# A fused attention and mixture-of-experts block on one core: inverse sums spread by transfers, router weights written behind the rows, and an output projection from high and low parts

## The chip, the cores and the metric

The kernel runs on one core of a Trainium2 chip. The metric is the device time of one execution in microseconds (us). The core has five engines that take their instructions in order: PE (matmul, with PEld for its weight loads), DVE, ACT, POOL and SP; SP issues most of the DMAs. L12 is line 12 of the kernel.

## The reference

For eight batches of 256 tokens of width 256, a modulated layer norm feeds attention with 32 query heads, 8 key and value heads of width 64, a sliding window and a sink logit; its output is projected, gated and added. A second modulated norm feeds 64 experts, six chosen a token, and a shared expert.

```python
q, k = rope(h @ Wq + bq) * SCALE, rope(h @ Wk + bk) * SCALE
probs = softmax(concat([where(window, q @ k.T, -1e9), sinks]))[..., :-1]
x = x + ga * (einsum('buqd,uqm->bqm', probs @ v, Wo) + bo)
h = layernorm(x) * (1 + cb) + sb
scores = sigmoid(h @ gate_w)                       # 64 experts in 8 groups, 4 groups kept
ids = top_k(masked(scores + bias), 6)
w = 2.5 * scores[ids] / sum(scores[ids])
out = (silu(rows @ w_gate) * (rows @ w_up)) @ w_down   # per expert, up to 48 rows (CAP) a batch
x = x + gb * (segment_sum(out * w) + silu(h @ ws_gate) * (h @ ws_up) @ ws_down)
```

## The kernel before

**Attention** is a loop of 66 steps n over 64 units of work: batch and group of heads are b, l = divmod(n - 2, 8). It is a software pipeline. In step n, PE makes scores(n) (4 mask products and 48 more), turns probabilities P0 and P1 of unit n - 1 (`turn_probs`, L1337), projects Q of unit n + 2 as 12 products of high and low f32r parts (`project`, L1289), turns P2 and P3, projects unit n - 2 out (`project_out`, L1372: 8 f32 products of heads_t with wo), turns the widened inverse sums of unit n - 1 (`turn_inverse`, L1363: 4 transposes) and multiplies probabilities with values (`values`, L1349). Where l is 4 or more (and batches follow) a second projection makes K and V of the next batch. All turned units go through two PSUM banks (tb0 and tb1) in the order that `step_units` (L141) writes down; a unit claims the bank that has been longest out of use and waits until its previous contents are drained.

ACT in step n widens the inverse sums (`widen_inverse`, L639, 128x8 to 128x512), copies P0 and P1 out of their banks (`turned_probs`, L604), computes the exponentials of the first head, copies P2 and P3, computes the other exponentials and the sink's, copies the turned sums out (`sums_out`, L652) and takes the high part of the rope (L637). At l=1 `norm2_scale` (L667) stands before the copies and at l=2 `router_out` (L683).

DVE in step n forms values, the inverse sums of unit n - 1 (`inverse_sums`, L821), multiplies the product of unit n - 2 with its sums (`heads_out`, L829), computes two pairs of row maxima (L802, L808), the ropes' products (L791), and between them parts of the second norm and of the routing of the batch before, by l: the choice at l=4, slots and scatter indices at l=5 (L1030, L1047), the weights of the chosen experts at l=6 (`route_weights`, L1063), and at l=1 and l=2 `route_match` (L1091), which finds a token's weight for each of its six slots into slot_weight. POOL adds ropes and scatters the rows to their experts' slots in xbuf. A row in xbuf has 256 values and 16 for slots and token (ROW = 272). SP loads gates, clears xbuf and ybuf from a block of zeros, and at the end of attention loads the first experts' weights.

**Experts** run in 16 chunks of four experts after the last batch's routing: rows are loaded, turned, multiplied with gate and up, and the products with w_down are copied out by ACT and scattered by POOL into ybuf, one row for each token and rank. **The combine** gathers a batch's six rows a token: for four ranks PE multiplies with a diagonal of the slot's weight, which ACT builds (L1787: 8 copies a batch), and DVE adds the other two ranks with their weights, multiplies with the gate and adds x.

## Time and profile before

| | us |
|---|---|
| median of 3 runs | 903.36 (898.71 to 904.38) |
| the profiled execution | 897.51, its span 895.7 |
| busy: PE, PEld | 828.4 (92%), 688.8 |
| busy: DVE, ACT, POOL | 670.5, 591.1, 398.2 |
| start, before the first scores | 0 to 26 |
| attention's steps | 26 to 738 |
| routing of the last batch | 738 to 775.6 |
| experts | 775.6 to 841.4 |
| combine | 841.4 to 895.7 |

The stretches are cut by hand on the timeline. A busy share says little by itself here: the engines are in order and pass work round a ring in each step, so the rows that count are those of single steps, with what ended each wait.

### The profile page before, as it was taken

Reading aid. Unit: us, or ns where it says so; the run is one execution under the profiler, and the core shown is the slowest. Engines: PE = TensorE matmul, PEld = TensorE weight load, DVE = VectorE, ACT = ScalarE, POOL = GpSimd, SP = SyncE. Lnnn points to the kernel's source line nnn. Section 1 sums busy time; section 2 is a strip of 40 time slices with the busy share of each in tenths; the row PEclk is TensorE's granted clock in tenths of the full one; section 3 lists DMA queues with packets and bytes.
Section 4 is the critical chain, followed back from the end, with each engine's and each line's share of the span. In section 5 each row is a group of like instructions: output and inputs, shape, how many; then the busy total and the mean of one; then the engine's idle time right before and its main releaser. Section 6 shows DMA issues by size and latency. Waiting matters only on the chain. (4 is left out here: it accounts for less than half of the span.)

```text
span 895.7 us, 22501 instructions
## 1 busy us (share of the span) xinstructions
PE 828.4 (92%) x8495; PEld 688.8 (77%) x8495; DVE 670.5 (75%) x1871; ACT 591.1 (66%) x1798; POOL 398.2 (44%) x358
## 2 busy tenths in 40 slices
PE   8899999999999999999999999999999988599375
PEld 7787888888788878887888788878887768477163
DVE  4786566887888788878887888788878748377055
ACT  3588667866786678677967796779677741045342
POOL 3644332366336633663457346724672442146300
PEclk9799999999999999999999999999999999899699
DMA  8812030204020301120001000100020379592485
GB/s 308 278 42 72 1 95 2 72 21 127 15 67 30 78 21 53 46 59 2 2 4 27 1 2 4 27 2 2 3 27 2 128 210 326 132 269 72 170 305 205
DMA packets 51403, 74.11 MB, mean 83 GB/s; under 512 B 10675, under 2 KB 43811, under 8 KB 51168
## 3 DMA queue, kind: packets, MB, share of 16 engines
q1 hardware_dynamic: 38400, 61.69, 21.1%
q10 hardware_dynamic: 7088, 6.88, 3.8%
q0 software_dynamic: 5808, 4.09, 1.6%
q8 instruction: 69, 1.13, 0.5%
q14 instruction: 38, 0.31, 0.1%
HBM read 50.49 MB, written 34.66 MB: 95 GB/s over the span
## 5 line engine op out<-in xcount | busy, mean ns | idle before, releaser
L660 ACT ACTIVATE probs<-sc,neg_max 128x256 f32<-128x256 f32 x512 | 236.6, 492 | 6.1 <-DVE neg_max L812 5.5
L604 ACT ACTIVATE probs_t<-tb 128x512 f32<-128x512 f32 x256 | 139.6, 594 | 101.6 <-PE tb L1345 100.3
L518 POOL TENSOR_TENSOR rope_a<-rope_a,rope_b 128x512 f32<-128x512 f32 x80 | 103.1, 1289 | 224.0 <-DVE rope_b L799 224.0
L805 DVE TENSOR_REDUCE row_max<-sc 128x4 f32<-128x1024 f32 x128 | 156.0, 1219 | 35.3 <-PE sc L1333 35.3
L1345 PE MATMUL tb<-ident,probs 128*128 128x128 f32 x1024 | 139.2, 277 | 9.5 <-issue 5.5
L1345 PEld LDWEIGHTS tb<-ident,probs 128*128 128x128 f32 x1024 | 111.9, 141 | 22.5 <-issue 13.7
L1359 PE MATMUL tb<-probs_t,v 128*64 128x256 f32 x1024 | 124.6, 385 | 0.0
L1382 PE MATMUL op<-wo,heads_t 128*128 128x256 f32 x512 | 122.2, 382 | 0.8 <-DVE heads_t L835 0.8
L205 POOL TENSOR_TENSOR q_t<-rope_a,q_t 128x512 fp32r<-128x512 f32 x64 | 82.7, 1292 | 89.4 <-ACT q_t L637 89.3
L660 ACT ACTIVATION_READ_ACCUMULATOR probs<-sc,neg_max 128x1 f32 x512 | 115.5, 226 | 0.0
L1333 PE MATMUL sc<-k_t,q_t 32*128 32x256 f32 x3072 | 110.8, 289 | 0.0
L525 POOL DMA_INDIRECT expert_rows_in<-h,scatter_index x89 | 87.3, 981 | 47.9 <-DVEq L1061 24.8
L1333 PEld LDWEIGHTS sc<-k_t,q_t 32*128 32x128 f32 x3072 | 97.8, 188 | 13.9 <-issue 13.9
L1382 PEld LDWEIGHTS op<-wo,heads_t 128*128 128x128 f32 x512 | 93.1, 192 | 11.5 <-DVE heads_t L835 1.2
L1306 PE MATMUL pj<-ht_hi,w_hi 128*128 128x256 f32 x312 | 95.7, 307 | 3.9 <-DVE rope_b L799 1.9
L1359 PEld LDWEIGHTS tb<-probs_t,v 128*64 128x64 f32 x1024 | 67.8, 136 | 39.7 <-issue 12.0
L1306 PE MATMUL pj<-ht_lo,w_hi 128*128 128x256 f32 x312 | 88.3, 283 | 0.0
L1306 PE MATMUL pj<-ht_hi,w_lo 128*128 128x256 f32 x312 | 88.2, 283 | 0.0
L799 DVE SCALAR_TENSOR_TENSOR rope_a<-pj,bias,cos 128x256 f32<-128x256 f32 x156 | 74.7, 479 | 16.7 <-PE pj L1306 16.4
L799 DVE SCALAR_TENSOR_TENSOR rope_b<-pj,bias,sin 128x256 f32<-128x256 f32 x156 | 74.1, 475 | 0.0
L642 ACT ACTIVATE inv_wide<-inv_sum 128x512 f32<-128x512 f32 x64 | 41.7, 652 | 44.5 <-DVE inv_sum L827 44.5
L1306 PEld LDWEIGHTS pj<-ht_hi,w_hi 128*128 128x128 f32 x312 | 59.3, 190 | 8.0 <-issue 5.9
(207 smaller groups left out, 1436.5 us busy)
## 6 DMA issues: line engine op xcount, KB each, us to landing
expert_rows_out<-zero SPq DMA_DIRECT2D x8, 1536.0 KB, 6.5
w_gate_up<-in_w_gate_up SPq DMA_DIRECT2D x16, 768.0 KB, 9.8
gathered<-expert_rows_out SPq DMA_DIRECT2D x8, 1536.0 KB, 8.6
w_down<-in_w_down SPq DMA_DIRECT2D x16, 384.0 KB, 12.6
expert_rows_in<-zero SPq DMA_DIRECT2D x1, 3264.0 KB, 12.9
mod_b<-modulation ACTq DMA_DIRECT2D x8, 384.0 KB, 6.5
rows<-expert_rows_in SPq DMA_DIRECT2D x13, 192.0 KB, 9.0
w_raw<-in_wqkv SPq DMA_DIRECT2D x8, 256.0 KB, 8.4
```

What stands on the lines that cost most here:

```text
L205: return dve_or_pool.tensor_tensor(lo, full, hi.bitcast(F32), ALU.subtract)
L518: nc.gpsimd.tensor_tensor(rope_a[:, job.par], rope_a[:, job.par], rope_b[:, job.par], ALU.add).then_inc(roped, 1)
L525: nc.gpsimd.indirect_dma_start(xbuf, bass.IndirectOffsetOnAxis(ap=scatter_index[:, i, j:j + 1], axis=0), h2[:, b % 2, i], None, bounds_che ...
L604: nc.scalar.activation(dst, tb[bank][:, :], ACT.Copy).then_inc(drained[bank], 1)
L660: nc.scalar.activation(probs[:, par, i, h], sc[:, h, i], ACT.Exp, bias=neg_max[:, par, i, h:h + 1], accum_out=row_sum[:, par, i, h:h + 1]) ...
L799: nc.vector.scalar_tensor_tensor(out, unit_bank(job)[:, e * S:(e + 1) * S], k["bias"][:, job.u, e:e + 1], table, ALU.add, ALU.mult).then_i ...
L805: nc.vector.tensor_reduce(row_max[:, par, :, heads].rearrange("p i h -> p h i"), sc[:, heads], AX.X, ALU.max)\
L1306: last = nc.tensor.matmul(unit_bank(job)[:, e * S:(e + 1) * S], lhs, rhs, start=(j == 0), stop=(j == len(terms) - 1))
L1333: last = nc.tensor.matmul(sc[:, h, i], q_t[at, par, qp, e, i * P:(i + 1) * P], k_t[at, g, kp, e], start=False, stop=(e == 1 and qp == 1), ...
L1345: last = nc.tensor.transpose(tb[bank][:, j * S + i * P:j * S + (i + 1) * P], probs[:, par, i, h, j * P:(j + 1) * P], ident[:])
L1359: last = nc.tensor.matmul(out[c * D:(c + 1) * D, m], v[:, g, j, h * D:(h + 1) * D], probs_t[:, h, j], start=(j == 0 and m == 0), stop=(j = ...
L1382: last = nc.tensor.matmul(op[:, i], heads_t[:, m, i * P:(i + 1) * P], k["wo"][:, s * 2 + m], start=(s == 0 and i == 0 and m == 0), stop=(s ...
```

## The change

**Inverse sums.** They are no longer widened by ACT, turned by PE and copied by ACT. PE turns the 128x8 sums themselves (`turn_sums`), DVE copies the 8x128 result to SBUF (`turned_sums`), and SP issues eight DMAs a step (`spread_inverse`), each of which reads one row of 128 sums and writes it to 64 partitions of sums_t. `heads_out` waits for them. The order of units in the turn banks changes with it.

**Output projection.** wo is split once into wo_hi (ACT) and wo_lo (POOL), one eighth a step in steps 1 to 8; heads_t is split a step into heads_hi (ACT, at the start of its step) and heads_lo (DVE), and PE makes 12 f32r products for 8 f32 ones.

**Router weights.** Each row in xbuf has two tails of 16 + 32 values with the weights of all 64 experts (ROW = 352, and the clear of xbuf grows from 3264 to 4224 KB). `route_match` and slot_weight go; `route_weights` moves from l=6 to l=5, ahead of the slots. The experts load 192 bytes a row of tail after a memset, ACT scales each output row by its weight as it copies it out, in two instructions for one, and the combine's diagonals go: PE multiplies with the identity and DVE adds without weights.

The core of the diff:

```diff
-        names += [f"P{h}" for h in range(R)] + ["SUMS", HEADS_UNIT]
+        names += ["P0", "P1", "SUMS", "P2", "P3", HEADS_UNIT]
...
+            def spread_inverse(n):
+
+                await_drained(sp, n + 1, "SUMS")
+                if n > 0:
+                    sp.wait_ge(heads_done, n)
+                for row in range(R * NT):
+                    c, at = row // R, row % R * P
+                    sp.dma_start(sums_t[c * D:(c + 1) * D, at:at + P].unsqueeze(1),
+                                 inv_t[row:row + 1].unsqueeze(1).to_broadcast((1, D, P))).then_inc(sums_in, 16)
+
...
+            def out_weights_low(s):
+                pool.wait_ge(wo_hi_done, s + 1)
+                split(nc.gpsimd, k["wo_hi"][:, 2 * s:2 * s + 2], k["wo_lo"][:, 2 * s:2 * s + 2], k["wo"][:, 2 * s:2 * s + 2])\
+                    .then_inc(wo_lo_done, 1)
...
-            def widen_inverse(n, par):
-
-                act.wait_ge(inv_done, n + 1)
-                nc.scalar.activation(inv_wide[:], inv_sum[:, par].unsqueeze(3).to_broadcast((P, NT, R, D)),
-                                     ACT.Copy).then_inc(inv_wide_done, 1)
+            def heads_high(n):
+                act.wait_ge(heads_done, n + 1)
+                if n > 0:
+                    act.wait_ge(op_done, n)
+                nc.scalar.activation(heads_hi[:], heads_t[:], ACT.Copy).then_inc(heads_hi_done, 1)
+
...
-            def sums_out(n):
-                if n > 0:
-                    act.wait_ge(heads_done, n)
-                copy_out(n + 1, "SUMS", sums_t[:])
-
...
-                if exists(n - 1):
-                    widen_inverse(n - 1, 1 - par)
+                if exists(n - 2):
+                    heads_high(n - 2)
...
+            def turned_sums(n):
+                bank = await_full(dve, n + 1, "SUMS")
+                nc.vector.tensor_copy(inv_t[:], tb[bank][0:R * NT, 0:P]).then_inc(drained[bank], 1)
 
             def heads_out(n):
 
                 product = await_full(dve, n + 1, HEADS_UNIT)
-                await_drained(dve, n + 1, "SUMS")
+                dve.wait_ge(sums_in, 16 * R * NT * (n + 1))
                 if n > 0:
-                    dve.wait_ge(op_done, n)
+                    dve.wait_ge(heads_lo_done, n)
                 nc.vector.tensor_tensor(heads_t[:].rearrange("p m s -> p (m s)"), tb[product][:], sums_t[:], ALU.mult)\
                     .then_inc(heads_done, 1)
 
+            def heads_low(n):
+                dve.wait_ge(heads_hi_done, n + 1)
+                split(nc.vector, heads_hi[:], heads_lo[:], heads_t[:]).then_inc(heads_lo_done, 1)
...
+            def route_weights(fb):
+
+                if fb > 1:
+                    dve.wait_ge(scattered, 16 * NT * K * (fb - 1))
+                pick(nc.vector.tensor_tensor(weight[:], sg[:, :, 0:E], sel[:], ALU.mult))
                 pick.ready()
-                if part == 0:
+                pick(nc.vector.tensor_reduce(wsum[:], weight[:], AX.X, ALU.add))
+                pick.ready()
+                pick(nc.vector.reciprocal(wsum[:], wsum[:]))
+                pick.ready()
+                pick(*[nc.vector.scalar_tensor_tensor(tails(fb)[:, :, q, META:],
+                                                      weight[:].rearrange("p i (e q) -> p q i e", q=2)[:, q], ROUTE_SCALE,
+                                                      wsum[:].unsqueeze(2).to_broadcast((P, NT, E // 2)),
+                                                      ALU.mult, ALU.mult) for q in range(2)])
...
+                    route_weights(fb)
                     route_slots(fb, 0)
...
-                if l == 6:
-                    for part in range(5):
-                        route_weights(fb, part)
...
+                    if pair == 0 and exists(n - 1):
+                        turned_sums(n - 1)
+                    if pair == 0 and exists(n - 2):
+                        heads_low(n - 2)
...
-            def turn_inverse(n):
-                pe.wait_ge(inv_wide_done, n + 1)
+            def turn_sums(n, par):
+
+                pe.wait_ge(inv_done, n + 1)
+                if tickets.after_values[n + 1, "SUMS"]:
+                    pe.wait_ge(heads_done, n)
                 bank = claim(n + 1, "SUMS")
-                for m in range(2):
-                    for i in range(NT):
-                        last = nc.tensor.transpose(tb[bank][:, m * S + i * P:m * S + (i + 1) * P],
-                                                   inv_wide[:, i, 2 * m:2 * m + 2].rearrange("p h d -> p (h d)"), ident[:])
-                last.then_inc(filled[bank], 1)
+                nc.tensor.transpose(tb[bank][0:R * NT, 0:P], inv_sum[:, par], ident[:]).then_inc(filled[bank], 1)
 
             def project_out(n, s, nb):
...
+                pe.wait_ge(heads_lo_done, n + 1)
+                if n < HKV:
+                    pe.wait_ge(wo_lo_done, n + 1)
...
-                        last = nc.tensor.matmul(op[:, i], heads_t[:, m, i * P:(i + 1) * P], k["wo"][:, s * 2 + m],
-                                                start=(s == 0 and i == 0 and m == 0),
-                                                stop=(s == HKV - 1 and m == 1), skip_group_check=True)
+                        rows = slice(i * P, (i + 1) * P)
+                        terms = ((heads_hi, k["wo_hi"]), (heads_hi, k["wo_lo"]), (heads_lo, k["wo_hi"]))
+                        for j, (a, w) in enumerate(terms):
+                            last = nc.tensor.matmul(op[:, i], a[:, m, rows], w[:, s * 2 + m],
+                                                    start=(s == 0 and i == 0 and m == 0 and j == 0),
+                                                    stop=(s == HKV - 1 and m == 1 and j == 2), skip_group_check=True)
...
+                    turn_sums(n - 1, 1 - par)
...
+            sp.wait_ge(meta_zeroed, 1)
...
-                nc.scalar.activation(out_rows[:, a % OUTS].rearrange("s p m -> s (p m)"), pd[a % 2][:], ACT.Copy)\
-                    .then_inc(out_done, 1)
+                if a == 0:
+                    act.wait_ge(early["meta_in"], 32)
+                for pair in range(CHUNK // 2):
+                    at = a * (CHUNK // 2) + pair
+                    nc.scalar.activation(out_rows[:, a % OUTS, pair], pd[a % 2][:, pair * M:(pair + 1) * M], ACT.Copy,
+                                         scale=meta[:, at, META + at:META + at + 1]).then_inc(out_done, 1)
...
-                        last = nc.tensor.matmul(bank[:, n * M:(n + 1) * M], diag[:, s % 2, n, j], gathered[:, s % GATHERS, n, j],
+                        last = nc.tensor.matmul(bank[:, n * M:(n + 1) * M], ident[:], gathered[:, s % GATHERS, n, j],
...
-                    for n in range(NT):
-                        so_far = pg[par][:, n * M:(n + 1) * M] if j == RANKS_PE else total[:, par, n]
-                        nc.vector.scalar_tensor_tensor(total[:, par, n], gathered[:, g, n, j],
-                                                       slot_weight[:, b * NT + n, j:j + 1], so_far,
-                                                       ALU.mult, ALU.add).then_inc(combine_step, 1)
-                    steps += NT
+                    so_far = pg[par][:].rearrange("p (n m) -> p n m", n=NT) if j == RANKS_PE else total[:, par]
+                    nc.vector.tensor_tensor(total[:, par], so_far, gathered[:, g, :, j], ALU.add).then_inc(combine_step, 1)
+                    steps += 1
```

What this moves, as the programs of the engines have it. PE, step 36, before: P0, P1, then the projection of Q, P3 (P2 alike), the output projection, the turn of the sums and the values, the first row of each. The waits name semaphores: drained0 and drained1 tell that a bank is free, probs_done counts exponentials, heads_done heads_t.

```order
L1345 MATMUL tb<-ident,probs 128x128 [waits drained1,probs_done]
...
L1345 MATMUL tb<-ident,probs 128x128 [waits drained0,heads_done,probs_done]
...
L1306 MATMUL pj<-ht_hi,w_hi 128x256 [waits pj_read,ht_ready]
...
L1345 MATMUL tb<-ident,probs 128x128 [waits drained0,probs_done]
...
L1382 MATMUL op<-wo,heads_t 128x256 [waits heads_done]
...
L1368 MATMUL tb<-ident,inv_wide 128x128 [waits drained1,inv_wide_done]
...
L1359 MATMUL tb<-probs_t,v 64x256 [waits drained0,drained1]
```

And in the change:

```order
L1371 MATMUL tb<-ident,probs 128x128 [waits drained1,probs_done]
...
L1371 MATMUL tb<-ident,probs 128x128 [waits drained0,heads_done,probs_done]
...
L1395 MATMUL tb<-ident,inv_sum 8x128 [waits drained1,inv_done]
L1332 MATMUL pj<-ht_hi,w_hi 128x256 [waits pj_read,ht_ready]
...
L1371 MATMUL tb<-ident,probs 128x128 [waits drained0,probs_done]
...
L1371 MATMUL tb<-ident,probs 128x128 [waits drained1,probs_done]
...
L1411 MATMUL op<-wo_hi,heads_hi 128x256 [waits heads_lo_done]
```

The turn of the sums stands ahead of the projection, and it claims bank 1, which P0 has filled a few rows before.

ACT, step 35 (l=1), before, from the widening to the copies of P0 and P1:

```order
L642 ACTIVATE inv_wide<-inv_sum 128x512 [waits inv_done]
L673 ACTIVATE h<-x,nmr,y 128x256 [waits scattered,norm_step]
L673 ACTIVATE h<-x,nmr,y 128x256
L604 ACTIVATE probs_t<-tb 128x512 [waits filled1]
L604 ACTIVATE probs_t<-tb 128x512 [waits filled0]
```

And in the change:

```order
L669 ACTIVATE heads_hi<-heads_t 128x512 [waits op_done,heads_done]
L700 ACTIVATE h<-x,nmr,y 128x256 [waits scattered,norm_step]
L700 ACTIVATE h<-x,nmr,y 128x256
L630 ACTIVATE probs_t<-tb 128x512 [waits filled1]
L630 ACTIVATE probs_t<-tb 128x512 [waits filled0]
```

The instruction at the head of ACT's step now waits for heads_t of unit n - 2 in place of the inverse sums of unit n - 1.

DVE, a step with l=5 and the start of the next (l=6), in the change:

```order
L1107 TENSOR_TENSOR weight<-sg,sel 128x128 [waits scattered]
L1109 TENSOR_REDUCE wsum<-weight 128x2 [waits route_step]
L1111 RECIPROCAL wsum<-wsum 128x2 [waits route_step]
L1113 SCALAR_TENSOR_TENSOR h<-weight,wsum 128x2x32 [waits route_step]
L1113 SCALAR_TENSOR_TENSOR h<-weight,wsum 128x2x32
L1069 SCALAR_TENSOR_TENSOR valid<-pos,sel 128x128 [waits drained1]
...
L866 TENSOR_TENSOR heads_t<-tb,sums_t 128x512 [waits heads_lo_done,sums_in,filled1]
L832 TENSOR_REDUCE row_max<-sc 128x2x2 [waits scores_done]
L839 SCALAR_TENSOR_TENSOR neg_max<-row_max,neg_sink 128x2x2 [waits row_max_done]
L858 COPY inv_t<-tb 8x128 [waits filled0]
L210 TENSOR_TENSOR heads_lo<-heads_t,heads_hi 128x512 [waits heads_hi_done]
```

The five rows ahead of `valid` stood a step later, behind the ropes of l=6 (L1066 to L1075 of the kernel before), and the last two rows are new between the first and the second row maxima.

## Rows read from the trace of the kernel before

**Rows 1.** Stretches: start:end, length, PE, PEld, DVE, ACT, POOL busy; PE clock, DMA, GB/s
```profile
131.80:738.00 606.20, 591.22 (x6337) 492.68 (x6336) 496.15 (x1393) 452.53 (x1398) 299.86 (x265) 1.00 0.14 38
...
728.60:732.00 3.40, 3.34 (x12) 2.64 (x11) 0.30 (x2) 1.52 (x3) 2.79 (x3) 0.50 0.83 193
```

**Rows 2.** PE's timeline of step 36: start, length, line, operation, count [idle before]
```profile
419.85 0.60 PE L1325 MATMUL sc<-mask_b,ident_b 128*128 128x256 bf16 x4
...
422.85 0.37 PE L1306 MATMUL pj<-ht_hi,w_hi 128*128 128x256 f32 x1
...
424.37 1.03 PE L1345 MATMUL tb<-ident,probs 128*128 128x128 f32 x8
425.25 1.89 PE L1382 MATMUL op<-wo,heads_t 128*128 128x256 f32 x8
426.97 0.60 PE L1368 MATMUL tb<-ident,inv_wide 128*128 128x128 f32 x4
427.50 1.95 PE L1359 MATMUL tb<-probs_t,v 128*64 128x256 f32 x16
429.38 0.28 PE L1325 MATMUL sc<-mask_b,ident_b 128*128 128x256 bf16 x1
```

**Rows 3.** The same step's timelines of ACT and of DVE
```profile
422.70 1.08 ACT L604 ACTIVATE probs_t<-tb 128x512 f32<-128x512 f32 x2 [1.66 <-PE tb L1345]
...
422.13 1.23 DVE L805 TENSOR_REDUCE row_max<-sc 128x4 f32<-128x1024 f32 x1 [0.70 <-PE sc L1333]
```

**Rows 4.** Step 35 (l=1): the timelines of PE and of ACT
```profile
409.77 0.37 PE L1306 MATMUL pj<-ht_hi,w_hi 128*128 128x256 f32 x1
...
412.00 1.11 PE L1345 MATMUL tb<-ident,probs 128*128 128x128 f32 x8 [0.55 <-ACT probs_t L604]
...
410.28 1.09 ACT L673 ACTIVATE h<-x,nmr,y 128x256 f32<-128x256 f32 x2 [1.26 <-DVE nmr L966]
411.28 1.06 ACT L604 ACTIVATE probs_t<-tb 128x512 f32<-128x512 f32 x2
```

**Rows 5.** A step with l=6: the timelines of PE and of DVE
```profile
466.35 0.63 PE L1345 MATMUL tb<-ident,probs 128*128 128x128 f32 x4 [0.61 <-issue]
466.74 0.36 PE L1306 MATMUL pj<-ht_hi,w_hi 128*128 128x256 f32 x1
...
465.57 0.68 DVE L835 TENSOR_TENSOR heads_t<-tb,sums_t 128x512 f32<-128x512 f32 x1
```

**Rows 6.** Groups by line: count | busy us, mean ns of one | idle before
```profile
L642 ACT ACTIVATE inv_wide<-inv_sum 128x512 f32<-128x512 f32 x64 | 41.7, 652 | 44.5 <-DVE inv_sum L827 44.5
...
L205 DVE TENSOR_TENSOR ht_lo<-ht_full,ht_hi 128x512 fp32r<-128x512 f32 x8 | 5.4, 681 | 0.0
```

**Rows 7.** DVE's timeline of that l=6 step, the routing weights
```profile
470.61 0.28 DVE L1066 TENSOR_TENSOR weight<-sg,sel 128x128 f32<-128x128 f32 x1
...
471.45 0.75 DVE L1072 SCALAR_TENSOR_TENSOR weight<-weight,wsum 128x128 f32<-128x128 f32 x1
```

**Rows 8.** PE's timeline near the end of attention
```profile
727.66 2.49 PE L1345 MATMUL tb<-ident,probs 128*128 128x128 f32 x12 [2.20 <-issue]
```

**Rows 9.** DMA: one queue, issues with their landings, and SP's queue
```profile
q1 hardware_dynamic: 38400, 61.69, 21.1%
...
expert_rows_in<-zero SPq DMA_DIRECT2D x1, 3264.0 KB, 12.9
mod_b<-modulation ACTq DMA_DIRECT2D x8, 384.0 KB, 6.5
...
modulation<-mod_t SPq DMA_DIRECT2D x1, 48.0 KB, 1.5
...
36.93 5.96 SPq L444 DMA_DIRECT2D gate_a<-modulation  x1
...
707.71 0.43 SPq L1569 DMA_DIRECT2D w_gate_up<-in_w_gate_up  x1
```

**Rows 10.** PE's timeline of the combine
```profile
859.75 3.69 PE L1732 MATMUL pg<-gathered,diag 128*128 128x256 f32 x16 [3.01 <-ACT diag L1787]
```

More of the change, by code:

```diff
@@ L42 @@
 SLOTS = E * CAP
-ROW = M + 16
+META = 16
+TAIL = META + E // 2
+ROW = M + 2 * TAIL
 ROUTE_SCALE = 2.5
@@ L163, in build @@
         ident = sb("ident", [P, P])
-        slot_weight = sb("slot_weight", [P, B * NT, K])
         early = dict(
-            rows=sb("rows", [HALF, ROWS, 2, M]), rows_in=[ctx.enter_context(nc.semaphore(f"rows_in{i}")) for i in range(ROWS)],
-            meta=sb("meta", [P, E // 2, ROW - M]), meta_in=ctx.enter_context(nc.semaphore("meta_in")))
+            rows_in=[ctx.enter_context(nc.semaphore(f"rows_in{i}")) for i in range(ROWS)],
+            meta_in=ctx.enter_context(nc.semaphore("meta_in")))
         with ExitStack() as c:
@@ L242, in attention @@
         heads_t = sb("heads_t", [P, 2, S])
+        heads_hi = sb("heads_hi", [P, 2, S], F32R)
+        heads_lo = sb("heads_lo", [P, 2, S], F32R)
         attention_end = nc.sbuf_base
-        more_expert_weights(nc, w, attention_end)
+        more_expert_weights(nc, w, attention_end - ROWS_BYTES)
+        early["rows"] = nc.alloc_sbuf_tensor_at("rows", [HALF, ROWS, 2, M], F32, offset=w["at"])
         row_max = sb("row_max", [P, 2, NT, R])
@@ L581, in start @@
                     weights_lo(u)
-                nc.gpsimd.memset(early["meta"][:], 0.0)
             def end():
@@ L1089, in count_scatters @@
                 nc.vector.tensor_copy(n_scatters[:], counts_f[:]).then_inc(scatters_counted, 1)
-            def route_match(fb, i):
-                pick.ready()
-                pick(*[nc.vector.scalar_tensor_tensor(match[:, j], key[:, i], ktop[:, i, j:j + 1], weight[:, i],
-                                                      ALU.is_equal, ALU.mult,
-                                                      accum_out=k["slot_weight"][:, fb * NT + i, j:j + 1]) for j in range(K)])
             def shared_out(fb):
@@ L1115, in ffn_early @@
                     norm2_shift(fb)
-                if l == 2 and fb > 0:
-                    route_match(fb - 1, 1)
             def ffn_products(b, l, part):
@@ L1231, in end @@
                 norm2_shift(fb)
-                for i in two:
-                    route_match(fb - 1, i)
                 norm2_modulate(dve, fb)
@@ L1249, in end @@
                 shared_act(dve, fb)
-                for part in range(5):
-                    route_weights(fb, part)
-                for i in two:
-                    route_match(fb, i)
                 shared_out(fb)
@@ L1540 @@
 ROWS_FIRST = 3
+ROWS_BYTES = ROWS * 2 * M * 4
 OUTS = 4
@@ L1575, in load_rows, with experts @@
         .then_inc(early["rows_in"][a % ROWS], 16)
-def experts(nc, t, w, early, x, ident, slot_weight, xbuf, ybuf, mod_dram):
-    held, rows, meta = w["held"], early["rows"], early["meta"]
+def experts(nc, t, w, early, x, ident, xbuf, ybuf, mod_dram):
+    held, rows = w["held"], early["rows"]
     with ExitStack() as c:
@@ L1780, in _ @@
             result_at = t["out"].rearrange("(t p) m -> p t m", p=P)
[L1781 to L1793 removed]
+            for s, b in enumerate(ORDER):
+                act.wait_ge(result_done, s + 1)
+                act.dma_start(result_at[:, b * NT:(b + 1) * NT], result[:, s % 2]).then_inc(written[s % 2], 16)
             for i in range(2):
@@ L1798, in _ @@
         def _(dve):
+            nc.vector.memset(meta[:], 0.0).then_inc(meta_zeroed, 1)
             nc.vector.memset(rows_t[:, :, :, CS:], 0.0).then_inc(padded, 1)
```

111 lines of the change are left out of this document (48 added, 63 removed).

## The prediction

> **What bounds the kernel now.** I read the table of stretches first. Fifty-six of the 66 attention steps take 606.20 us, 10.8 us a step, and PE is busy in 591.22 of them at a granted clock of 1.00 [rows 1]: attention, four fifths of the span, is bound by PE, and what counts is whether PE runs back to back. So I read step 36 on PE's timeline [rows 2]. Scores start at 419.85 and the next ones at 429.38, 9.53 us without a gap. The reader sees in it what the change touches: the output projection lasts from 425.25 to 426.97 (1.72 us for 8 matmuls), the turn of the widened inverse sums from 426.97 to 427.50 (0.53 us for 4). Then ACT and DVE in the same step [rows 3]: ACT copies P0 and P1 out in 1.08 us from 422.70, 0.54 each; DVE's first row maximum starts at 422.13, as the scores end, and takes 1.23 us. PE started the projection of Q at 422.85, before P0 had been copied (423.24): nothing held it there. Last, the two steps of a batch in which PE does stop. In step 35 (l=1) ACT waits 1.26 us for DVE's nmr, scales the second norm from 410.28, copies P0 only from 411.28, and PE waits 0.55 us at P2 [rows 4]; the projection had run from 409.77 under that. In the step with l=6 DVE is late with heads_t, 465.57, after the routing of l=5, and the second half of P0 and P1 starts at 466.35 after 0.61 us idle; the projection follows at 466.74 [rows 5].
>
> **The change, step by step.** PE's gain first. Twelve f32r products stand for eight f32 ones. The projection of Q is the same twelve (128x256, high and low parts) and runs from 422.85 to about 424.37, 1.52 us, where P2 follows it; so 0.20 us comes off. Four turns of 0.53 us become one of eight columns, at most a quarter, 0.13: 0.40 off. About 0.6 us a step, 38 us over 64 steps, if PE remains back to back.
>
> It does not. The turn of the sums now stands between P1 and the projection and takes the bank that P0 left, so PE waits for ACT's copy of P0. In step 36 that copy ends at 423.24, about 0.1 before PE sees it, while PE would be there at 422.85: 0.5 us of waiting takes nearly the whole gain. The exponentials that follow P2 and P3 on ACT move later by the same 0.5, and they release the next scores. So a plain step comes out at its old length, between -0.15 and +0.3; over all plain steps I take -2 us. ACT itself loses the widening and the copy of the turned sums, and gains the high part of heads_t, but all of these lie under PE.
>
> DVE gets two more instructions between the row maxima: the copy of the turned sums, a small one with a wait, 0.3, and the low part of heads_t. The same subtraction at 128x512 took 681 ns [rows 6]. So 1.0 us a step, which lies under PE in a plain step (DVE waits 0.70 us for scores in step 36) and not where DVE is already late.
>
> - **l=1, seven times.** nmr comes 1.0 us later, since heads_t and the norm's Newton steps queue behind step l=0's row maxima. ACT's scaling starts at 411.28 where it was 410.28, P0 is copied from 412.28 to 412.82, and the projection starts at about 412.95 instead of 409.77, 3.2 us later. PE's former wait of 0.55 is in that; ACT's copies of P2, P3 and six exponentials follow 2.4 or so later than before, and the next scores need them: 2.4 x 7 = +17.
> - **l=6, six times.** The weights of routing move from l=6 to l=5, ahead of the slots: from 470.61 to 472.20 in the row before, about 1.3 us without the last product that goes [rows 7]. heads_t then comes 1.0 + 1.3 later and ends near 468.55. ACT must first take its high part (0.65, as the copy that widens [rows 6]), then copy P0 (0.54), and only then PE turns the sums: the projection starts near 469.85, 3.1 us later than 466.74. Less the 0.7 of PE's own gain, +2.4 x 6 = +14.5.
> - **Clock.** These 13 stops are over 2 us long. The trace has one such: PE idle for 2.20 us before 727.66 [rows 8], and then a granted clock of 0.50 (1.2 GHz) from 728.60 to 732.00 [rows 1], work of 3.34 us at half speed, 1.7 us lost. None of 13 gives 0, all 22; I take 10.
> - **Transfers of the sums.** Eight DMAs of 32 KB on SP's queue a step. One issue takes SP's queue 0.43 us, with its step to the next some 0.46, so 3.7 us for eight [rows 9]; the landing of a small piece took 1.5 us (modulation, 48 KB), that of a 384 KB broadcast 6.5 us, 59 KB/us, by which 256 KB need 4.3 us. The copy of the turned sums ends 1.8 us after the scores, so the sums lie there 7.0 to 8 us after them, and the step is 9.53 long with heads_t (0.68) needed before the next row maximum: hidden, by under 1 us at the upper bound. Its cover is that the eight issues overlap their transfers; each us over the slack would come 64 times.
> - **Start, end.** The first spread stands on SP's queue behind a clear that grows from 3264 to 4224 KB. The old one took 12.9 us and the next issue behind it was held for 5.96 us [rows 9]: 16.7 us by size, +4 for step 2. The last steps wait for sums by DMA, and the last batch's routing gets its weights ahead of its slots: +2. Other steps heavy on DVE (l=4): between 0 and 1.0 each, +2 in all.
> - **Experts.** Twelve early weight loads move behind the last spread, and the metadata (three times as large) are loaded after a memset; PE's first chunks are covered by rows loaded early: +1.5, between 0 and 5. Splitting ACT's output copy costs under 0.4 us a chunk, off PE's path.
> - **Combine.** The diagonals go; PE waited 3.01 us for the first of them [rows 10], DVE has two additions for four: -3.5, between -1 and -5, as the gathers bound the rest.
> - The removed matches free 2.3 us of DVE at l=1 and l=2, where DVE waits for scores anyway: 0. The splits of wo in steps 1 to 8 fit ACT's and POOL's idle time: 0.
>
> Sum: -2 + 17 + 14.5 + 10 + 4 + 2 + 2 + 1.5 - 3.5 = +45.5 us. Against the profiled execution's own 897.51 us (span 895.7) that is 943; the median of the runs, 903.36, stands 5.9 above this execution, so I forecast 948.
>
> **Rivals.** *The transfers bind.* All 32 KB of a DMA come out of one partition's row of 512 bytes, read 64 times, and no row shows that. The nearest price against me: q1 moved 61.69 MB in 21.1% of 16 engines' span, 20.4 KB/us for an engine [rows 9]. If one row serves no more than one engine's share, 256 KB take 12.8 us, and the loop (12.8, a landing of 1.8, heads_t 0.68, row maximum and copy 1.8) is 17.1 us against 10.8: about 1280. Between this and the broadcast's 4.3 us lies all that transfers above 6.5 us would cost, 64 us for each us: 990 at 7.5.
> By the Trainium skill, "SBUF — State Buffer", section "Door 1: The DMA port swizzle", partitions 0 to 3 sit on one port and 4 to 7 on another, 27.2 GB/s a port; the eight source rows would then need 4.8 to 9.6 us, and the estimate by that page is between no loss and about 1090. No run here shows it yet.
>
> *PE's gain is kept*, the other side. If P0's copy were out by the time PE has turned P1, or the two stops were absorbed by ACT's freed 1.3 us a step, 38 us come off and the combine's 3.5: about 862. It is decided by one figure, P0's copy ending no later than 0.43 us after P1's turn starts; the row says 0.54 for the copy alone, starting after P0's last turn. Against it also the l=1 row, where P0 is copied 1.5 us after PE wanted the projection.
>
> *No net change.* The stops at l=1 and l=6 cost half of what I say, no clock falls, and steps with the second projection keep 0.3 us each: 897 to 908.
>
> **How the numbers follow.** Forecast 0.51 (its own range 920 to 975: no clock loss and 1.6 a stop below, all clock loss and slow landings above); transfers 0.21, of which half lies under 1060; gain kept 0.17; no net change 0.11. The range 885 to 1060 leaves out about 0.1 above and 0.1 below. A measurement of this kernel tells about 1% from no change, 894 to 912 being "same": slower takes the forecast and the transfers, 0.72; same 0.11; faster 0.17.
>
> **What would show it.** On PE: a wait of about 0.5 us ahead of the 8x128 turn of the sums, released by ACT's copy of P0, in each plain step, of 3 us at l=1 and l=6; the output projection at 1.5 us. On DVE: heads_t at l=6 ready 2.3 us later. Steps of about 9.5 plain, 2.4 longer at l=1 and l=6. The granted clock of the stretch up to 738 below 1.00. If heads_t waits for sums_in in plain steps, the transfers are the cause; if the turn of the sums waits for nothing, I am wrong on the other side.

## The result

The changed kernel takes 1148.34 us (median of 4 runs, 1143.85 to 1151.68) against 901.62 before: 1.273 times the time, with an interval of 1.267 to 1.280. Ratios, here and below, compare fast executions alone. I had forecast 948, within 885 to 1060. The direction was right, and the mechanism is that of the rival that I gave 0.21. The kernel that comes nearest to the forecast's own sum, the one with a single transfer a step below, has less than a third of the loss, 72 of 250 us.

Where the time went, from the profiled executions (895.7 us before, 1145.8 after), cut at PE's first scores, the scores of step 63, the last output projection, the first turn of an expert's rows and the last product with w_down:

| stretch, us | before | after |
|---|---|---|
| to the first scores | 26.1 | 26.5 |
| to step 63 | 689.2 | 907.8 |
| last steps | 22.3 | 37.3 |
| last batch's routing | 38.1 | 46.0 |
| experts | 58.2 | 70.2 |
| combine | 61.8 | 58.0 |

The loss lies in the attention steps, 219 us, and in what follows them, 31. The row of steps 10 to 62 of the changed kernel says the same (start:end, length, then the busy time of PE, PEld, DVE, ACT and POOL, PE's clock, DMA share, GB/s):

```profile
168.60:934.30 765.70, 611.83 (x6235) 506.00 (x6234) 498.53 (x1327) 418.69 (x1315) 293.22 (x256) 0.91 0.46 39
```

The same 53 steps before:

```profile
131.80:715.30 583.50, 571.92 (x6184) 478.02 (x6183) 486.47 (x1366) 442.44 (x1369) 290.21 (x255) 1.00 0.12 31
```

53 steps take 765.70 us, 14.4 a step, and PE, still the busiest, is busy for 611.83 of them, 80%. The waits of DVE and the DMA part of the page name what the steps wait for. DVE's waits for the sums, and in the second line the same instruction before, idle for 17.7 us in all:

```profile
DVE heads_t L866 <- DMA sums_t<-inv_t: 215.0, 58, 10.8
```

```profile
L835 DVE TENSOR_TENSOR heads_t<-tb,sums_t 128x512 f32<-128x512 f32 x64 | 43.8, 684 | 17.7 <-PE tb L1359 9.7 <-ACT sums_t L604 7.2 <-issue 0.3
```

```profile
q1 hardware_dynamic: 79360, 79.88, 49.1%
```

heads_t waits for the spread sums in 58 of 64 steps. The queue moves 18 MB more than before [rows 9], and its packets take 49.1% of the 16 engines' span where it was 21.1%. One round on the timelines of DVE, SP and PE:

```profile
508.62 0.69 DVE L866 TENSOR_TENSOR heads_t<-tb,sums_t 128x512 f32<-128x512 f32 x1 [5.41 <-DMA sums_t<-inv_t]
...
512.18 0.27 DVE L858 COPY inv_t<-tb 8x128 f32<-8x128 f32 x1
...
512.48 5.97 SPq L465 DMA_DIRECT2D sums_t<-inv_t  x8
...
523.10 0.69 DVE L866 TENSOR_TENSOR heads_t<-tb,sums_t 128x512 f32<-128x512 f32 x1 [1.95 <-DMA sums_t<-inv_t]
```

From one heads_t (508.62) to the first issue (512.48) are 3.86 us: heads_t, four ropes' products, a row maximum and the copy of the turned sums. From the first issue to the next heads_t are 10.62. Their sum, 14.5 us, is the length of this round, and the mean step is 14.4. The reader sees a ring that goes through DVE and SP's queue, with PE mostly waiting beside it (in 35 of the 64 rounds DVE's copy waits for PE's turn of the sums too, 15.5 us in all):

```profile
509.41 0.63 PE L1371 MATMUL tb<-ident,probs 128*128 128x128 f32 x4 [2.98 <-issue]
510.61 0.27 PE L1395 MATMUL tb<-ident,inv_sum 128*8 128x128 f32 x1 [0.57 <-ACT probs_t L630]
511.02 0.42 PE L1332 MATMUL pj<-ht_hi,w_hi 128*128 128x256 f32 x1
```

P1 waits 2.98 us; its row names no releaser, but P1 has heads_done among its waits, heads_t ends at 509.31 and P1 starts at 509.41. The turn of the sums then waits 0.57 for ACT's copy of P0, where 0.5 was forecast.

### The profile page after: what moved, and what is told of

Its sections match the earlier page's. It is cut to its first block and busy times, and to the rows that moved or that the text cites. A ratio compares the mean times of both kernels' runs of the same rounds, so it can differ in the third digit from the quotient of the medians.

```text
span 1145.8 us, 23037 instructions
## 1 busy us (share of the span) xinstructions
PE 882.2 (77%) x8559; PEld 727.3 (63%) x8559; DVE 686.3 (60%) x1792; ACT 551.6 (48%) x1694; POOL 410.0 (36%) x365
## 3 DMA queue, kind: packets, MB, share of 16 engines
q1 hardware_dynamic: 79360, 79.88, 49.1%
## 5 line engine op out<-in xcount | busy, mean ns | idle before, releaser
L1371 PE MATMUL tb<-ident,probs 128*128 128x128 f32 x1024 | 169.8, 308 | 126.1 <-issue 123.1
L538 POOL TENSOR_TENSOR rope_a<-rope_a,rope_b 128x512 f32<-128x512 f32 x80 | 102.4, 1280 | 422.0 <-DVE rope_b L826 422.0
L1371 PEld LDWEIGHTS tb<-ident,probs 128*128 128x128 f32 x1024 | 131.9, 159 | 147.2 <-issue 139.8
L669 ACT ACTIVATE heads_hi<-heads_t 128x512 fp32r<-128x512 f32 x64 | 40.4, 631 | 301.4 <-DVE heads_t L866 301.4
L866 DVE TENSOR_TENSOR heads_t<-tb,sums_t 128x512 f32<-128x512 f32 x64 | 44.2, 690 | 215.0 <-DMA sums_t<-inv_t 215.0
L1332 PE MATMUL pj<-ht_hi,w_hi 128*128 128x256 f32 x312 | 110.2, 353 | 6.5 <-DVE rope_b L826 4.0
L1359 PEld LDWEIGHTS sc<-k_t,q_t 32*128 32x128 f32 x3072 | 99.2, 191 | 14.5 <-issue 14.5
L210 POOL TENSOR_TENSOR q_t<-rope_a,q_t 128x512 fp32r<-128x512 f32 x64 | 81.9, 1280 | 72.7 <-ACT q_t L663 72.6
L1332 PE MATMUL pj<-ht_hi,w_lo 128*128 128x256 f32 x312 | 102.9, 330 | 0.0
L1332 PE MATMUL pj<-ht_lo,w_hi 128*128 128x256 f32 x312 | 102.9, 330 | 0.0
L1411 PE MATMUL op<-wo_hi,heads_hi 128*128 128x256 f32 x256 | 80.6, 315 | 7.9 <-DVE heads_lo L210 7.9
L1332 PEld LDWEIGHTS pj<-ht_hi,w_hi 128*128 128x128 f32 x312 | 73.3, 235 | 15.3 <-issue 10.5
L1332 PEld LDWEIGHTS pj<-ht_hi,w_lo 128*128 128x128 f32 x312 | 74.7, 239 | 0.0
## 6 DMA issues: line engine op xcount, KB each, us to landing
expert_rows_out<-zero SPq DMA_DIRECT2D x8, 1536.0 KB, 10.1
w_gate_up<-in_w_gate_up SPq DMA_DIRECT2D x16, 768.0 KB, 20.4
```

Source lines behind the costliest of these rows:

```text
L210: return dve_or_pool.tensor_tensor(lo, full, hi.bitcast(F32), ALU.subtract)
L538: nc.gpsimd.tensor_tensor(rope_a[:, job.par], rope_a[:, job.par], rope_b[:, job.par], ALU.add).then_inc(roped, 1)
L1332: last = nc.tensor.matmul(unit_bank(job)[:, e * S:(e + 1) * S], lhs, rhs, start=(j == 0), stop=(j == len(terms) - 1))
L1359: last = nc.tensor.matmul(sc[:, h, i], q_t[at, par, qp, e, i * P:(i + 1) * P], k_t[at, g, kp, e], start=False, stop=(e == 1 and qp == 1), ...
L1371: last = nc.tensor.transpose(tb[bank][:, j * S + i * P:j * S + (i + 1) * P], probs[:, par, i, h, j * P:(j + 1) * P], ident[:])
L1411: last = nc.tensor.matmul(op[:, i], a[:, m, rows], w[:, s * 2 + m], start=(s == 0 and i == 0 and m == 0 and j == 0), stop=(s == HKV - 1 an ...
```

## The experiments

**Which part costs what.** Three kernels take the change apart. First the transfers: one of eight is left.

```diff
-                for row in range(R * NT):
+                for row in range(1):
...
-                dve.wait_ge(sums_in, 16 * R * NT * (n + 1))
+                dve.wait_ge(sums_in, 16 * (n + 1))
...
+                nc.vector.memset(sums_t[:], 0.002)
```

> The changed kernel with one of the eight transfers a step left (row 0); the other seven eighths of the spread sums are not written, they hold a constant set at the start. First theory: the transfers of the sums bind every step (from the first issue to heads_t 10.6 us in the median step, with heads_t, a row maximum and a copy behind them a loop of 13.8 to 14.6 us). Without them only the stops that the prediction summed are left: 930 to 960 us, plain steps near 9.5 us, steps of l=1 and l=6 about 2.4 longer than before. Rival: the steps are long by the order on the engines (the turn of the sums ahead of the projection, the high part ahead of ACT's copies), and the sums arrive late only because the step is long: above 1100 us.

970.0 us, ratio 1.078 (1.074 to 1.082): 178 us of the 250 between the profiled spans go with seven transfers (968.0 against 1145.8), and the rival (above 1100) is out. The time is above the 930 to 960 that I expected. The forecast had put the transfers at nothing, so this kernel is the nearest to its sum, and its own range, 920 to 975, holds it. heads_t waits for the sums once, for 3.6 us. Stretch and turn of the sums in this kernel:

```profile
143.30:769.20 625.90, 563.97 (x6237) 465.24 (x6236) 509.82 (x1325) 418.48 (x1315) 293.65 (x256) 0.99 0.14 29
```

```profile
L1396 PE MATMUL tb<-ident,inv_sum 128*8 128x128 f32 x64 | 17.5, 274 | 37.7 <-ACT probs_t L630 37.7
```

11.8 us a step against 11.0 before (583.5 us for the same 53); PE waits 37.7 us, 0.59 a step, ahead of the turn of the sums, always for ACT's copy of P0.

Then the whole path of the sums is put back as it was (widened by ACT, turned behind the output projection, copied by ACT), and in a second kernel the f32 output projection too:

```diff
-                    turn_sums(n - 1, 1 - par)
...
                 if exists(n - 2):
                     project_out(n - 2, (n - 2) % HKV, b)
+                if exists(n - 1):
+                    turn_inverse(n - 1)
```

> The changed kernel with the inverse sums as before (widened by ACT, turned by PE behind the output projection, copied by ACT; no transfers), the output projection in three products and the weights behind the rows as changed. Theory: the spread sums are the whole loss in attention; what is left is 13 us off PE (0.2 us on 64 steps), some stops at l=1 and l=5 from DVE's 0.7 us and the routing weights (3 to 12 us), the combine's gain of 3.5 and the experts' start: 890 to 915 us. Rival: the high and low parts of heads_t make the stops (ACT's high part ahead of the copies of P0 and P1, DVE's low part between the maxima), which stay: 930 to 960 us.

918.3 us, ratio 1.023 (1.018 to 1.027): just above the range. The spread sums are 232 of the 250 us (913.3 against 1145.8). The rival (930 to 960) is out, but the three products do not pay.

```diff
-                        terms = ((heads_hi, k["wo_hi"]), (heads_hi, k["wo_lo"]), (heads_lo, k["wo_hi"]))
...
+                        last = nc.tensor.matmul(op[:, i], heads_t[:, m, i * P:(i + 1) * P], k["wo"][:, s * 2 + m],
```

> The changed kernel with the inverse sums and the f32 output projection as before: only the router weights behind the rows are left of the change. Theory: attention as before but for the routing weights at l=5 (0 to 8 us), the combine 3 us shorter, the experts' start later by the wait of ACT's first output copy for the metadata: 895 to 910 us. Where the 13.5 us that the experts lost with one row of sums come from the weight loads that stood behind the spreads, the experts take 58 to 61 us here as before; where they come from the metadata (192 bytes a row instead of 64), they take 68 to 72 us here too.

905.2 us, ratio 1.008 (1.005 to 1.011), within the expected range. The experts take 59.6 us, so the metadata's size is not their loss. The ladder of profiled spans is 895.7 (before), 905.1 (weights behind the rows), 913.3 (three products too), 968.0 (sums turned early, one transfer), 1145.8 (all transfers): 9, 8, 55 and 178 us. By the ratios, which use more executions, the steps are about 7, 13, 50 and 176. Not all of the 55 belongs to the place of the turn: 34 lie in attention up to step 63, 17 in the last routing and the experts, where the weights stand behind the last spread (below), and 4 in the combine.

By l, the mean length of a step over batches 1 to 6 (from scores to scores, us):

| | l=0 | 1 | 2 | 3 | 4 | 5 | 6 | 7 | sum |
|---|---|---|---|---|---|---|---|---|---|
| before | 9.55 | 12.99 | 9.54 | 9.99 | 11.66 | 11.93 | 11.82 | 11.07 | 88.55 |
| weights only | 9.55 | 12.99 | 9.53 | 9.98 | 11.65 | 12.43 | 12.28 | 11.06 | 89.46 |
| old sums | 10.09 | 13.50 | 9.24 | 10.60 | 12.14 | 12.86 | 11.74 | 10.76 | 90.93 |
| one row | 10.10 | 15.27 | 9.83 | 10.88 | 12.58 | 13.33 | 12.00 | 11.05 | 95.04 |
| after | 11.31 | 19.85 | 9.83 | 15.44 | 13.91 | 16.83 | 11.83 | 17.07 | 116.05 |

The table cuts at the scores, and in the changed kernel time moves from one l to its neighbour by that cut (19.85 and 9.83). Cut at heads_t, its rounds have a mean of 13.0 to 16.2 us for each l, near the 14.5 of the ring.

**Why the transfers are slow.** The packets of one step (unit 35; DMA records of the trace, in order of their start, in eight groups of 64 packets: time from the first issue, median length of a packet in ns), in the changed kernel and in the next three. Where transfers overlap, a group mixes packets of two:

```
       rows on 0 to 7   rows on 0-3, 32-35   order 0,4,1,5,..   rows 4 apart
  1    1.12-2.45  168     1.12-2.44  174      1.12-2.16  122    1.12-2.16  121
  2    2.24-3.75  228     2.22-3.72  220      1.98-2.80  110    2.03-2.81  102
  3    3.53-5.02  222     3.51-4.97  215      2.63-3.45  118    2.65-3.44   98
  4    4.80-6.04  220     4.77-6.29  214      3.26-4.11  110    3.30-4.08  106
  5    5.87-6.28   27     6.11-7.53  211      3.91-4.73  107    3.92-4.70  102
  6    6.11-7.34  246     7.36-8.74  212      4.54-5.36  114    4.57-5.35  104
  7    7.11-8.76  253     8.59-10.00 209      5.18-6.01  110    5.19-6.02  104
  8    8.54-9.99  116     9.83-11.14 206      5.81-6.80  105    5.84-6.81   94
```

In the changed kernel (left) the first four transfers of 32 KB, from partitions 0 to 3, take 1.2 to 1.5 us each with packets of some 220 ns and are through after 4.9 us, 26 KB/us, but the fifth, from partition 4, is through in 0.4 with packets of 27. By the Trainium skill, "SBUF — State Buffer", section "Door 1: The DMA port swizzle", partitions 0 to 3 and 32 to 35 share one port, 4 to 7 sit on another, and a port carries 27.2 GB/s. My prediction had left that rule to a sentence of its own. Three kernels test it; positions or the order change, and with the positions the turn grows to 32 or 64 columns (DVE's copy of it stays at 0.28 us):

```diff
-                                 inv_t[row:row + 1].unsqueeze(1).to_broadcast((1, D, P))).then_inc(sums_in, 16)
+                                 inv_t[4 * row:4 * row + 1].unsqueeze(1).to_broadcast((1, D, P))).then_inc(sums_in, 16)
```

> The changed kernel with the eight turned rows on partitions 0, 4, 8 to 28 instead of 0 to 7 (the sums are turned as 32 columns of which every fourth is used). In the changed kernel seven of the eight transfers take 1.2 to 1.4 us with packets of about 220 ns, and the fifth, the first one from partition 4, takes 0.4 us with packets of 27 ns. Theory of the source port: rows of partitions 0 to 3 are read through one port, those of 4 to 7 through another, and 16 engines queue at it; with every row on another port all are like the fifth, the last packet comes 7.0 us after the first issue instead of 10.1, bound by the issues (6.05 us for eight), and some 3 us come off 64 steps: 945 to 975 us. Rival, issue and packets: 512 packets of 512 bytes and eight issues cost what they cost from any partition: 1135 to 1160 us.

Ratio 1.107 (1.097 to 1.117), where the changed kernel has 1.273: some 150 us come off for the place of eight rows in SBUF. The rival (1135 to 1160) is out. The last packet comes at 7.0 us in the median step, as expected; but the packets take some 100 ns and not 27, so the transfers are not all like the fifth, and the time, some 996 us by the ratio, is above the 945 to 975 that I expected, as the kernel with one transfer already takes 970.

```diff
+                                 inv_t[row % 4 + 32 * (row // 4):row % 4 + 32 * (row // 4) + 1].unsqueeze(1).to_broadcast((1, D, P))).then_inc(sums_in, 16)
```

> The changed kernel with the eight turned rows on partitions 0 to 3 and 32 to 35. Theory of the source port: all eight are behind one port, the fifth transfer loses its lead (packets of 220 ns instead of 27, 1.3 us instead of 0.4), the last packet comes 10.9 to 11.2 us after the first issue, about 0.9 us on 64 steps: 1190 to 1215 us. Rival, that the fifth is quick because it is the first one to another half of the destination: nothing changes, 1140 to 1160 us, and the fifth keeps its 27 ns.

1211.5 us, ratio 1.346 (1.340 to 1.352), and the fifth transfer has lost its lead (211 ns for 27), though its destination is the same as in the changed kernel. In the step shown, 256 KB leave these partitions between 1.12 and 11.14 us, 26 KB/us. By the Trainium skill's rule of one port for them an estimate from its 27.2 GB/s is 9.6 us; the trace agrees, with 10.0.

```diff
-                for row in range(R * NT):
+                for row in (0, 4, 1, 5, 2, 6, 3, 7):
```

> The changed kernel with its eight transfers issued in the order 0, 4, 1, 5, 2, 6, 3, 7, nothing else. Theory of the source port: neighbours in the queue are read through different ports, so an engine that is done with one reads the next while the others still queue; the last packet comes 7.5 to 8.5 us after the first issue instead of 10.1, and 960 to 1040 us come out. Rival, issue and packets, or a limit of one transfer at a time: 1135 to 1160 us.

994.6 us, ratio 1.105 (1.100 to 1.110): the order of eight lines of one queue is worth 154 us. The last packet comes at 7.0 us, sooner than the 7.5 to 8.5 that I expected. With this order a step is 12.0 us long. The stretch and DVE's wait here, and DVE's wait with all rows behind one port, read

```profile
150.60:787.70 637.10, 569.73 (x6236) 470.57 (x6236) 503.42 (x1325) 418.60 (x1315) 294.98 (x257) 0.98 0.41 47
```

```profile
DVE heads_t L866 <- DMA sums_t<-inv_t: 53.5, 33, 10.8
```

```profile
DVE heads_t L866 <- DMA sums_t<-inv_t: 284.9, 58, 12.3
```

53.5 us of waiting (alternating), 215.0 (changed kernel), 284.9 (one port). Both groups of partitions were there all along in the changed kernel; its queue read them one after the other, four transfers each. With the alternation the eight issues take 4.95 us in the median step, the same as with rows 4 apart, and the packets keep up with them. This kernel stands within 0.2 us a step of the kernel with one transfer (637.10 and 625.90 for 53 steps).

**The place of the turn.** Two kernels with one transfer move the turn of the sums behind P3 (the first line and the last lines), the second also its copy on DVE behind the ropes (the lines between).

```diff
+        names += ["P0", "P1", "P2", "P3", "SUMS", HEADS_UNIT]
...
-                    if pair == 0 and exists(n - 1):
-                        turned_sums(n - 1)
...
+                if exists(n - 1):
+                    turned_sums(n - 1)
...
-                    turn_sums(n - 1, 1 - par)
...
                         turn_probs(n - 1, 1 - par, h)
+                    turn_sums(n - 1, 1 - par)
                 if exists(n - 2):
                     project_out(n - 2, (n - 2) % HKV, b)
```

> The kernel with one transfer of eight a step (the rest of the sums a constant), and the turn of the sums moved behind P3 as it stood before, so that PE does not wait for ACT's copy of P0 ahead of the projection. Theory of the prediction: the stops at l=1 and l=5 or 6 and 0.5 us of waiting in plain steps hang on that place: 970 us fall to 925 to 945. Rival: ACT's row of copies behind heads_hi and the norm sets these steps wherever the turn stands: 960 to 980 us.

1113.0 us, ratio 1.238 (1.232 to 1.244): neither theory. DVE's copy remained between the row maxima and now waits there for PE, and the second pair of maxima and the low part of heads_t stand behind it, so that the output projection, next on PE, waits for DVE in turn (67.1 us, in 64 steps):

```profile
DVE inv_t L858 <- PE tb L1396: 150.8, 64, 4.4
```

> The kernel with one transfer of eight (the rest of the sums a constant), the turn of the sums behind P3 on PE and also its copy behind the ropes' products on DVE. With the turn alone moved, DVE waited 150.8 us for it between the row maxima, and 1113 us came out. Theory: it is the pair of places that costs; with both behind, neither PE nor DVE waits for the other ahead of its longer work, and most of the stops of 970 us in attention are gone: 925 to 950 us. Rival: the high and low parts and the weights' early place make the stops: 960 to 985 us.

973.6 us, ratio 1.082 (1.076 to 1.088), in the rival's range. This does not settle the split of the 55 us. Plain steps gain 0.4 (9.41 at l=2) and l=3 0.8, but l=4 and l=5 lose 0.7 and 1.0, and the experts 3: attention up to step 63 is 6 us shorter, the rest 12 longer. But neither kernel puts the turn back where it stood, as my expectation for the first has it. Before the change, and in the kernel with the old sums, the output projection lies between P3 and the turn, and with the old sums PE waits there for ACT's copies for 0.6 us in all. Right behind P3 it still waits, and heads_t now waits 35.6 us for the one transfer:

```profile
PE tb L1396 <- ACT probs_t L630: 25.9, 62, 1.0
```

So both early places, with 37.7 and 25.9 us, keep a part of the stops. A turn behind the output projection was not run with the new path, and the rest of the 34 us stays open.

**DVE's low part.** In the kernel with the old sums POOL takes it.

```diff
-                    if pair == 0 and exists(n - 2):
-                        heads_low(n - 2)
...
+                if exists(n - 2):
+                    heads_low(n - 2)
```

> The kernel with the old inverse sums, three products and weights behind the rows, with the low part of heads_t taken by POOL (idle from about 464 to 467 in a step) instead of DVE between the row maxima. Theory: the three products save 0.3 us of PE a step (l=2 is 9.24 with them, 9.54 without), and DVE's 0.7 us gives that back at l=0, 1, 3, 4 and 5; without it on DVE 10 to 25 us come off: 890 to 908 us. Rival: ACT's high part, or PE itself, sets these steps: 914 to 922 us.

961.3 us, ratio 1.069 (1.067 to 1.071), 43 us worse than on DVE, where 890 to 908 was expected. From l=1 to l=6 it does gain (67.6 us for six steps against 70.1), but at l=0 and l=7 POOL's scatters stand ahead of it and PE waits; and DVE pays for POOL's new work. PE's wait, and the negated maxima on DVE here and, in the last line, with the low part on DVE:

```profile
PE op L1408 <- POOL heads_lo L210: 48.1, 15, 6.0
```

```profile
L847 DVE SCALAR_TENSOR_TENSOR neg_max<-row_max,neg_sink 128x4 f32<-128x4 f32 x128 | 66.2, 517 | 4.4
```

```profile
L841 DVE SCALAR_TENSOR_TENSOR neg_max<-row_max,neg_sink 128x4 f32<-128x4 f32 x128 | 32.5, 254 | 4.4
```

The mean hides two cases. Where no POOL instruction runs beside it, this instruction takes 162 to 167 ns in both kernels. At l=7 it takes 3.9 us six times, beside three POOL instructions back to back, the new subtraction in their middle, and ends as the last of them does (411.83 to 415.76, with POOL's from 411.98 to 415.73).

**The experts' start.** ACT's first output copy waits for the metadata, and PE behind it; the changed kernel's SP, ACT and PE show it:

```profile
1019.79 13.26 SPq L1661 DMA_DIRECT2D meta<-expert_rows_in  x2
...
1038.70 0.84 ACT L1796 ACTIVATE out_rows<-pd,meta 128x256 f32<-128x256 f32 x2 [5.40 <-DMA meta<-expert_rows_in]
...
1043.60 0.66 PE L1723 MATMUL ph<-ident,hid 128*96 128x128 f32 x2 [7.48 <-DVE hid L1838]
```

Two issues that took 2 us before take 13.26, behind weights that were moved behind the last spread. The first rows come late by the same queue: PE waits 14.76 us for them at the end of the routing, where it waited 7.4 before. PE's busy time in the experts is 4.3 us longer besides, at a granted clock of 0.84 for 0.94. In the kernel with the alternating order the weights go back to step 62:

```diff
+                if n == NG_ALL - 2:
...
+                    for a in range(w["first"]):
+                        load_weights(sp, t, w, a)
```

> The changed kernel with its transfers in the order 0, 4, 1, 5, 2, 6, 3, 7 and the six early chunks of weights issued at step 62, ahead of the last two spreads, where they stood before. Theory: the experts lose 8 to 13 us because the weights, moved behind the last spread, fill SP's queue ahead of rows and metadata; issued early, experts (67.2 us with the order alone) take 59 to 62 and the last routing 40 to 43 instead of 48.5, less 2 to 6 us that the last two spreads lose to the weights' traffic: 980 to 990 us against 994.6. Rival: the metadata themselves are late: no more than 3 us change.

998.9 us, ratio 1.110 (1.107 to 1.113). The experts fall to 58.3 us from 67.2 and the last routing to 38.4 from 48.5, as expected; but the last steps grow to 50.4 from 31.7, and the time is above the 980 to 990 that I expected. The sums of unit 62 wait behind the weights' traffic:

```profile
824.31 0.69 DVE L867 TENSOR_TENSOR heads_t<-tb,sums_t 128x512 f32<-128x512 f32 x1 [19.94 <-DMA sums_t<-inv_t]
```

So in both places that I tried the price of the weights is paid while the sums travel by the same queue; another engine's queue was not tried. No version that I ran beats the kernel before.

## Why the prediction was wrong, step by step

- **Transfers of the sums: the step that failed.** I took the sums to lie there 7 to 8 us after the scores, by the rate of a broadcast from DRAM (59 KB/us), and put their wait at nothing. That row reads no partition; the eight rows do, and leave at 26 KB/us: first packet 1.12 us after the first issue, the last at 10.1, heads_t at 10.6 (medians), and heads_t waits 215.0 us for them in all. My bound from the other side, 20.4 KB/us for an engine's share, was the nearer of the two, and the rival that rests on it named the ring and its parts. I weighed it at 0.21 because it looked like a limit of one engine. Its sums were loose: its own parts give about 1300 and not 1280, and 7.5 us come to 967 on the time before or 1012 on the forecast, not to 990. The sentence on the Trainium skill went from no loss to about 1090, its upper end by the same ring with 9.6 us; that end was the nearest figure of the text. What both missed is DVE's other work between heads_t and the next row maximum, 0.8 us on the mean (1.5 where ropes' products stand there, as in the round shown), and the losses of the next points. Issues too were dearer: 6.05 us for eight in the median step (4.95 with the alternation), not 3.7.
- **PE's gain.** For the output projection right in size, 1.51 us (457.80 to 459.31 in the kernel with the old sums):

```profile
457.80 0.36 PE L1408 MATMUL op<-wo_hi,heads_hi 128*128 128x256 f32 x1
...
459.31 0.60 PE L1390 MATMUL tb<-ident,inv_wide 128*128 128x128 f32 x4
```

  It is not kept. With the old sums l=2 gains 0.3 and l=7 too, while l=0, 1, 3 and 4 lose 0.5 to 0.6 against before, and l=5 0.4 against weights only. With the low part on POOL l=1 and l=5 fall by 1.3 and 0.4, so DVE's 0.7 us counts there; l=3 and l=4 hardly change (10.65 and 12.06), and theirs stays open. I had put l=3 and l=0 among the plain steps.
- **The wait ahead of the turn** was to be 0.5 us in plain steps: with one row it is 0.34 to 0.57 on the mean for each l but l=1. Right. **l=1**: 2.4 forecast, 2.28 measured with one row (15.27 less 12.99), with 2.03 of waiting at the turn, for ACT's copy of P0, where 3 was forecast. The place is right, the size in part luck: three of the six steps run at a granted clock of 1.00 and are 1.4 to 1.7 longer than before, the other three at 0.89 to 0.90 and some 3 longer. One of each, behind the same wait of 2.13:

```profile
247.00:261.73 14.73, 11.88 (x121) 9.53 (x122) 9.98 (x27) 10.22 (x29) 4.99 (x4) 1.00 0.04 4
437.50:453.63 16.13, 13.09 (x121) 10.83 (x122) 9.96 (x27) 10.10 (x29) 5.01 (x4) 0.89 0.04 5
```

- **l=6**: the mechanism shows elsewhere. l=6 grows by 0.18 with one row and l=5 by 1.40: the second projection of l=5 waits 0.86 us for DVE's attn, and at l=6 P1 waits no longer than before (0.53 for 0.55), so by then the lateness is paid. The weights alone cost 0.5 at each of the two; the 2.4 forecast was mis-sized.
- **Clock**: 10 us forecast for 13 stops. With one row the stretch has 0.99, and the three l=1 steps at the lower clock have 1.2 us more of PE's work each (13.1 for 11.9): some 4 us in batches 1 to 6, and none at l=6. In the changed kernel the stretch has 0.91, and projections run at half speed behind a wait of 3 us (granted clock 0.55 from 510.9 to 513.7, 0.21 us from one product to the next where it was 0.12). That goes with PE's busy time, 612 us for 564 in the same steps, under waits for the sums: there no time of its own can be shown.
- **Start** +4 for step 2: with one transfer step 2 is 5.1 longer (14.63 for 9.55), its transfer's last packet coming 9.7 us after the issue where 2.3 is the median. Right for one transfer; with all eight step 2 is 9.4 longer, the first sums taking 14.7 us to their last packet. **End** +2: 15 in the last steps with all transfers and -1 with one, and 6 to 8 more in the routing.
- **Experts** +1.5, at most 5: 12 us. I had priced the weights' move by PE's cover and not by what the full queue does to the rows and to the metadata, which the first output copy now needs.
- **Combine** -3.5: -3.8, and PE's wait for a diagonal is gone. The size is not settled: the same combine takes 57.5 us with the old sums and 61.4 with one row, 61.8 before.

## What to carry to other kernels

A transfer whose source is a few partitions is priced by the ports behind these partitions, not by its bytes and not by a rate read from a transfer out of DRAM; with several such transfers in one queue, neighbours should leave through different ports (154 us here). Where no row shows the kind of source, the cheap bound must not stand in for the value, above all in a term that recurs in every step. An engine's copy that is replaced by a transfer puts a latency in a ring of in-order engines: sum the ring first, from the landing round to the next issue, and compare it with the step.

## What the runs showed of the hardware

Transfers that read one partition's 512 bytes 64 times, one behind the other from partitions 0 to 3 and 32 to 35, go at 26 KB/us in all, with packets of mostly 205 to 220 ns; from partitions 0 to 3 and 4 to 7 in turn the same packets take some 110 ns, and 27 in the one transfer whose partition lies in the other group than those ahead of it. The order of eight issues in one queue moved the kernel by 154 us. A DVE instruction on 128x4 elements, 162 to 167 ns with POOL idle, took 3.9 us beside three POOL instructions back to back and ended as the last of them did; its mean rose from 254 to 517 ns when POOL took 64 subtractions of 128x512 more.
